# Leaving out the dummy TensorE products of an eight-layer network kernel

### What does this kernel compute?

```python
x = x + _layernorm(_L0_attn_ref(_layernorm(x), ...))   # scan mixer + feed-forward
x = x + _layernorm(_L0_ffn_ref(_layernorm(x), ...))    # 8 experts, top 2, and a shared one
x = x + _layernorm(_L1_attn_ref(_layernorm(x), ...))   # global, then local attention, 16 heads
x = x + _layernorm(_L1_ffn_ref(_layernorm(x), ...))    # 2 x (attention, 8 GELU experts)
x = x + _layernorm(_L2_attn_ref(_layernorm(x), ...))   # local attention
x = x + _layernorm(_L2_ffn_ref(_layernorm(x), ...))    # 8 experts
x = x + _layernorm(_L3_attn_ref(_layernorm(x), ...))   # gated slot attention, scanned over tokens
x = x + _layernorm(_L3_ffn_ref(_layernorm(x), ...))    # 8 experts, bf16, and a shared one
```

### What was edited?

All calls of `keep_warm`, the method itself, its counts and the set that it looks at are left out. Nothing else is changed.

```diff
-WARM_NORM, WARM_ADDED, WARM_OF_NORMED = 5, 4, 2
-WARM_PROJECT, WARM_ATTEND, WARM_OUT, WARM_MEAN, WARM_GATE = 4, 2, 1, 3, 8
...
-    def keep_warm(self, pe, count, bank=7):
-        if "masks" in self.warm:
-            for i in range(count):
-                pe.matmul(self.PS[:, bank, :], self.ident_bf[:], self.mask_bf["spread"][:, 0:512], start=True, stop=True)
...
                 net.after(pe, "pe")
-                net.keep_warm(pe, sum(WARM_OF_NORMED if of_normed(s) else WARM_ADDED if steps[s][-1] is not None else WARM_NORM
-                                       for s in range(len(steps))))
                 done = NT * (len(steps) - 1)
...
             ins.then_inc(proj_ready, 1)
-            net.keep_warm(pe, WARM_PROJECT)
             pe.wait_ge(padded, 1)
...
             net.ends["pe"] = (turned, 1)
-            net.keep_warm(pe, WARM_ATTEND)
...
             ins.then_inc(turned, 1)
-            net.keep_warm(pe, WARM_OUT)
             pe.wait_ge(in_sbuf, 1)
...
             net.ends["pe"] = (ready, 1)
-            net.keep_warm(pe, WARM_OUT)
...
-                net.keep_warm(pe, WARM_MEAN, bank=0)
                 pe.wait_ge(mean_ready, 1)
                 gate_logits(net, pe, 7, w["L1f_gw"][:, l, :], mean, logits_ready)
-                net.keep_warm(pe, WARM_GATE, bank=0)
```

More of the change, by code:

```diff
@@ L93, in __enter__ @@
         net.done = {g: (net.landed[g], 16) for g in self.groups}
-        net.warm = net.warm | set(self.groups)
         @net.block.sync
@@ L139, in __init__ @@
         assert [s.num for s in sems] == list(range(sems[0].num, sems[0].num + 2 * NSIG))
-        self.warm = set()
         self.sems, self.sections = (sems[:NSIG], sems[NSIG:]), 0
```

### Where does the old version spend its time?

How to read it: one execution, slowest core, us unless ns; L and a number is a source line. 1 busy time by engine, 2 the same in 40 slices (tenths; PEclk the granted TensorE clock), 3 DMA queues, 4 the chain that set the end, 5 groups by cost and what they waited for, 6 DMA issues and landing times. The chain is left out here.

```text
span 462.0 us, 6642 instructions; the slowest of 8 cores (457.3 to 462.0 us)
## 1 busy us (share of the span) xinstructions
PE 350.8 (76%) x2289; PEld 208.1 (45%) x2289; DVE 269.6 (58%) x779; ACT 169.0 (37%) x345; POOL 69.3 (15%) x102
## 2 busy tenths in 40 slices
PE   0468777767678799788686868549898999895694
PEld 0346635444444599555264443235544444322232
DVE  2367943242463412363535445668999999984453
ACT  3345325452423744424543223296301010111362
POOL 2001100000000200000000000023465665440100
PEclk9979968999899999799997997876999999987655
DMA  8999920000000000000000000000000000000000
GB/s 213 330 337 330 329 86 1 1 0 1 1 1 1 2 0 1 0 1 1 1 2 0 1 1 0 1 1 0 1 1 0 3 0 1 1 1 0 1 1 11
DMA packets 2161, 19.28 MB, mean 42 GB/s; under 512 B 208, under 2 KB 720, under 8 KB 1232
## 3 DMA queue, kind: packets, MB, share of 16 engines
q1 hardware_dynamic: 2128, 18.86, 12.8%
HBM read 18.73 MB, written 0.13 MB: 41 GB/s over the span
## 5 line engine op out<-in xcount | busy, mean ns | idle before, releaser
L262 PE MATMUL PS<-masks 128*128 128x512 bf16 x121 | 37.9, 446 | 11.4 <-PEq L101 9.4
L130 ACT ACT_TABLE_LOAD x29 | 37.2, 1283 | 20.0 <-PEq L101 19.4
L1675 POOL TENSOR_TENSOR big<-big,qk 128x256 f32<-128x256 f32 x53 | 39.4, 744 | 31.3 <-DVE big L1630 24.7
L1047 ACT ACTIVATE big<-PS 128x1536 f32<-128x1536 f32 (+1 forms) x20 | 26.4, 1324 | 39.6 <-PE PS L972 39.6
L1568 PE MATMUL PS<-big,w_l_mixer 128*128 128x256 f32 x128 | 40.7, 400 | 0.3 <-ACT qk L1605 0.3
L1573 PE MATMUL PS<-big,w_l 128*32 128x256 f32 x128 | 40.6, 401 | 0.1
L947 PE MATMUL PS<-masks 128*128 128x256 bf16 (+1 forms) x128 | 21.7, 294 | 11.4 <-DVE qk L1061 6.2
L410 PE MATMUL PS<-w_l_mixer,R 128*128 128x128 f32 x24 | 7.2, 367 | 28.0 <-DVE R L379 17.9
L1057 DVE TENSOR_REDUCE turned<-PS 128x4 f32<-128x512 f32 (+2 forms) x24 | 20.3, 887 | 12.6 <-PE PS L956 12.6
L1598 ACT ACTIVATE qk<-PS 128x256 f32<-128x256 f32 x22 | 8.5, 384 | 46.0 <-DVE big L1625 46.0
L262 PEld LDWEIGHTS PS<-masks 128*128 128x128 bf16 x121 | 12.5, 111 | 28.0 <-issue 19.7
(11 more groups left out here) (312 smaller groups left out, 738.3 us busy)
## 6 DMA issues: line engine op xcount, KB each, us to landing
w_l_up<-in_l_up SPq DMA_DIRECT2D x2, 2048.0 KB, 33.6
w_l_down<-in_l_down SPq DMA_DIRECT2D x2, 2048.0 KB, 39.3
w_l_experts<-in_l_experts SPq DMA_DIRECT2D x1, 3038.0 KB, 14.2
w_l<-in_l SPq DMA_DIRECT2D x1, 2800.5 KB, 54.5
w_l_attend<-in_l_attend SPq DMA_DIRECT2D x1, 1724.0 KB, 22.5
w_l_mixer<-in_l_mixer SPq DMA_DIRECT2D x1, 864.0 KB, 47.5
masks<-in_masks SPq DMA_DIRECT2D x1, 688.0 KB, 17.5
w_l_mixer<-in_l_mixer SPq DMA_DIRECT2D x1, 529.0 KB, 15.3
```

The source lines that it names most:

```text
L130: act.activation(net.scratch[:, net.tables:net.tables + 1], net.w["eps"][:, 0:1], func)
L262: pe.matmul(self.PS[:, bank, :], self.ident_bf[:], self.mask_bf["spread"][:, 0:512], start=True, stop=True)
L1047: act.activation(ex[g % 2][:, :, 0:cols], PS[:, base:base + 4, 0:cols], ACT.Exp, scale=scale).then_inc(exp_ready, 1)
L1675: pool.tensor_tensor(b_w[m % DEPTH], b_e[m % DEPTH], QV[m // DK % 2], ALU.mult).then_inc(b_prod_pool, 1)
```

### How long did it take before?

| what | value |
|---|---|
| time, median of 3 runs | 475.94 us (465.13 to 479.23) |
| the profiled execution's own time | 463.8 us |
| its span, slowest core | 462.0 us |
| TensorE busy (PE) | 350.8 us, 76% |
| VectorE busy (DVE) | 269.6 us, 58% |
| ScalarE busy (ACT) | 169.0 us, 37% |
| GpSimd busy (POOL) | 69.3 us, 15% |
| mean granted TensorE clock, slowest core | 0.890 |

### Did it help?

Run time went up by 3.6%.

| | before | without the dummies |
|---|---|---|
| time, median of 4 runs | 470.84 us (465.13 to 479.23) | 487.98 us (481.49 to 493.79) |
| ratio, 95% interval | | 1.0358 (1.0296 to 1.042) |
| profiled execution, its time and its longest core | 463.8 us, 462.0 us | 481.49 us, 479.7 us |
| spans of the 8 cores in it | 457.3 to 462.0 us | 472.8 to 479.7 us |
| mean granted TensorE clock of the longest core | 0.890 | 0.811 |

The kernel is slower by 17 us, clear of the measurement's uncertainty. In many executions some cores ran the dense work between about 40 and 202 us at a granted clock of 0.81 and ended some 12 us later, so from here on cores that show that level are compared with each other, and so are cores that do not.

The account below looks back on a forecast made before the run. It took chains of small VectorE and ScalarE steps, not TensorE's load, to bound the kernel where the change acts, with dummies holding up the clock. 14 + 3 - 1 = 16 us slower; predicted 490 us, range 474 to 508 us.

Parts of the forecast that it names:

- terms that sum to 16 us: Whole kernel without dummies: 14 us for cold stretches plus 3 us for later warming minus 1 us given back.
- The dummies are hidden: In waits on VectorE and ScalarE: nearly all 37.9 us of 121 dummy products is hidden; removal gives back 1 us.
- The row quoted for it: Profile row for norms' transposes: they waited another 17.9 us for VectorE in five places, behind the dummies.
- Three stretches: 88-100, 148-160, 220-232 us and dense stages behind: 1.2 GHz without dummies; 25 us of work cost 21 more, 14 on chain.
- the forecast's factor of 1.85: TensorE product of 128x256 f32: 384 ns in a warm stage, 712 ns in a cold one.
- Stages that already start cold warm later: Stages already starting at the low clock: without dummies they warm a little later, costing another 3 us.
- The upper end: Attention, whose TensorE load has gaps at every step, stays cold for longer: up to 508 us.
- The other side: Real work and other products keep the clock up, or cold products hide behind VectorE and ScalarE: 474 us.

### Why was the prediction right?

The forecast was 490 us, with terms that sum to 16 us (on 475.94 us, the median then known, they make 492), because the clock would fall where the dummies had filled thin stretches. Measured were 487.98 us against 470.84 us, slower by 17 us, a ratio of 1.0358 (1.0296 to 1.042).

**The main cause.** The dummies' work in the array held TensorE's granted clock at 2.4 GHz through stretches of small dependent steps; without it the clock falls to 1.2 GHz there, and the real products in them and at the start of the dense stage behind them run slower. The number that shows it: with all 121 dummies issued but only 64 of 512 columns wide, the same 6642 instructions, cores ended at 472.9 to 476.2 us at a clock of 0.817 to 0.831; at full width they end at 457.3 to 462.0 us at 0.889 to 0.905; without dummies at 472.8 to 479.7 us. With the dummies 8 columns wide the median core was within 0.7 us of the one without dummies (477.45 and 478.15 us), or within 1.3 us where a third level of the clock, 0.81, was granted for part of both runs. The Trainium skill, page "TensorE: Matmul & The Clock Gate", section "What's actually happening", says that the throttled state is the default and that activity releases it; the traces agree, since the clock was at 0.50 from 232 to 244 us, after the dummies were gone, where it had been at 1.00.

**The dummies are hidden, so leaving them out gives back about 1 us.** Right as to hidden: in the kernel before, the 121 dummies stand in 25 groups, and behind each of them TensorE still waited 0.17 to 2.77 us for VectorE or ScalarE. Without them the idle time ahead of the norms' transposes grew from 28.0 to 60.5 us, and those waits still end on VectorE. The row quoted for it was misread: of the 17.9 us that these transposes waited in five places, 13.0 us in two places lie ahead of the first dummy, which starts at 59.9 us. Behind dummies they waited 10.3 us in nine places, counting the waits for either of VectorE's two lines that write `R`. The 1 us itself is too small to be seen in these runs.

**Three stretches and the dense stages behind them run cold; 25 us of work cost 21 us more, two thirds of that on the chain, 14 us.** The mechanism is right, two sizes are not. By start times of the same VectorE instructions the lag grew from 0.2 to 2.9 us between 91 and 104 us, from 4.7 to 6.8 us between 135 and 163 us, and from 6.5 to 12.2 us between 225 and 248 us: 2.7 + 2.1 + 5.7 = 10.5 us, not 14. The real products of the same stretches took 10.4 us more by TensorE's records, not 21 us. With the forecast's factor of 1.85 that is about 12 us of work run cold, an estimate, where it counted 25 us. The factor itself was near enough: the record of one such product grew from 379 to 634 ns, 1.67 times, but a pack of eight from 1.99 to 3.78 us, 1.90 times. And what is lost is not hidden: 10.4 us more work cost 10.5 us of lag, not two thirds of it, and over the whole kernel 16.6 us more work (316.0 to 332.6 us) cost 17.7 us of span. The two errors partly cancel, and that is luck. Where the engines hand small tiles to each other, each product has somebody waiting for it.

**Stages that already start cold warm later, 3 us.** Too small: outside the three stretches the lag grew by 7.1 us (17.6 - 10.5), among others by 1.8 us from 104 to 135 us, 3.3 us from 248 to 312 us and 2.1 us after that. Most of it is not what this term names. Dummies had also stood between 111 and 118 us and between 277 and 299 us, in thin stretches that the forecast did not list. And the 2.1 us at the end show on the longest core alone, so it is partly chance that the total came out closer than its parts.

**The upper end: attention stays cold.** It did not. The clock was 0.58 in the window in which an attention stage began (100 to 104 us) and 1.00 from 104 us.

**The other side, no slower than 474 us, because real work keeps the clock up or the cold products hide.** Neither: the mean clock fell from 0.890 to 0.811, and the span grew by as much as the product time (17.7 and 16.6 us).

Stretch by stretch the cause is shown for the sequence experts of layer 1. With the 11 dummies around their gate put back alone, the stage's first eight products took 1.99 us again instead of 3.78 us, and the stage took 10.29 or 10.30 us from logits to first addition on all eight cores, as before the change, instead of 14.32 us on the longest core and 11.68 us on one where the clock came back earlier. The other steps are read from the two traces and were not tried one by one. Leaving out only the dummies outside the norms lost 8.9 us, leaving out only those of the norms 11.2 us, and leaving out both 13.4 us. So the losses do not add up, and the worth of a dummy depends on which others are there; in which stretches it does was not tried.

### What carries over to other kernels?

In a kernel of many small dependent stages look at the granted clock by stretch beside the busy share: products that nobody reads, placed in waits that end on another engine, cost nothing here, and without them it took 3.6% longer. What matters is the work that they put into the array, not the instruction; an eighth of the width gave back a quarter at most, most of it in one stage. To size such a change, list every stretch that the dummies fill, count the real work that runs cold in it up to the point where the clock comes back, and count that work in full.

### What was not expected of the hardware?

**A third level of the clock.** The windows below are of the kernel without dummies, core 2 and then core 0, in one execution.

```profile
172.00:196.00 24.00, 24.00 (x133) 21.74 (x132) 4.33 (x17) 11.53 (x29) 0.00 (x0) 0.81 0.00 1
```

```profile
172.00:196.00 24.00, 20.66 (x148) 19.44 (x147) 5.59 (x20) 10.56 (x24) 0.00 (x0) 0.99 0.00 1
```

Core 2 ended at 490.2 us, core 0 at 475.9 us. The level, 0.81 of full speed, appears at about 40 us and is gone by about 202 us; in the profiled executions it was on all cores, or on six, four or none. The Trainium skill, page "TensorE: Matmul & The Clock Gate", section "Seeing it yourself", describes a peak-current limit that takes the whole die to 13/16 of the clock. The figure agrees (13/16 = 0.8125); the extent does not: here the level went by pairs of neighbouring cores, 2, 3, 6 and 7 in one profile and 0, 1, 6 and 7 in another. What picks the pairs stays open. By the medians of the cores with and without it in the kernel without dummies (489.8 and 478.15 us) it costs 11.7 us, more than half of what the change costs.

**A busy share by the records is not enough.** In the kernel before, the last stage's experts ran at 0.50 although TensorE's records cover most of the time, 87 to 99% of each 4 us from 440 to 456 us. The two fullest windows:

```profile
440.00:444.00 4.00, 3.95 (x18) 1.64 (x17) 2.11 (x9) 2.48 (x8) 0.00 (x0) 0.50 0.00 0
448.00:452.00 4.00, 3.87 (x17) 1.95 (x18) 2.19 (x9) 2.67 (x10) 0.00 (x0) 0.50 0.00 0
```

The stage stayed at 0.50 for its whole length, so a full busy share by the records does not say that the clock is up. Only the granted clock in the row does.
